# Taking turns between score and maximum matmuls within a slot of a fused attention kernel

## The diff under test

In TensorE's `body`, the iterations in which both steps are paired (0 to 5) already put score, maximum half, score, maximum half one after the other in each half of a slot. Now all iterations do so, except iteration 6, where step 6 is paired and step 7 is not; it keeps two scores and then two halves. Iterations -1 and 31 have only one of the two kinds. The order differs from before in iterations 7 to 30. The other engines' programs and the waits of each matmul group are the same.

```diff
                     for half in range(2):
                         for use in (first_chores, mid_chores)[half](g, n):
                             chore(g, pair, use)
-                        if paired(g) and paired(g + 1):
+                        if paired(g) and not paired(g + 1):
                             for k in range(2):
                                 score(g, pair, n, 2 * half + k)
+                            for k in range(2):
                                 max_scores(g, pair, 2 * n + half, k)
                             continue
-                        if has_b(g):
-                            score(g, pair, n, 2 * half)
-                            score(g, pair, n, 2 * half + 1)
-                        if has_max(g):
-                            max_scores(g, pair, 2 * n + half, 0)
-                            max_scores(g, pair, 2 * n + half, 1)
+                        for k in range(2):
+                            if has_b(g):
+                                score(g, pair, n, 2 * half + k)
+                            if has_max(g):
+                                max_scores(g, pair, 2 * n + half, k)
                     for t in pv_slots(g, n):
                         pv(g, pair, t)
```

## The computation

```python
x = x + attn(layernorm(x), Wq, bq, Wk, bk, Wv, bv, Wo, bo)   # softmax(q k^T / sqrt(8)) v
nodes = {-1: layernorm(x)}
for c in range(6):
    q = ew[c, 0] * (nodes[c - 1] @ We[eq] + be[eq])
    k = ew[c, 1] * (nodes[snode] @ We[ek] + be[ek])
    v = ew[c, 2] * (nodes[mid] @ We[ev] + be[ev])
    o = mha(q, k, v, Wq[c], Wk[c], Wv[c], Wo[c])             # 8 heads, softmax over 1024 keys
    nodes[c] = act_w[c] * o + q
x = x + layernorm(nodes[5], ln_g, ln_b)
```

## Baseline

| what | value |
|---|---|
| time, median of 3 runs (lowest to highest) | 3278.85 us (3277.76 to 3282.3) |
| profiled execution, its own time | 3271.45 us |
| span of its profile | 3269.7 us |
| TensorE matmul busy | 3080.4 us, 94% |
| VectorE busy | 2711.5 us, 83% |
| ScalarE busy | 2233.4 us, 68% |
| granted TensorE clock, mean over the span | 0.968 |

### Its profile

How to read it: one execution, slowest core, us unless ns; L and a number is a source line. 1 busy time by engine, 2 the same in 40 slices (tenths; PEclk the granted TensorE clock), 3 DMA queues, 4 the chain that set the end, 5 groups by cost and what they waited for, 6 DMA issues and landing times.

```text
span 3269.7 us, 96897 instructions
## 1 busy us (share of the span) xinstructions
PE 3080.4 (94%) x37357; PEld 1136.6 (35%) x37357; DVE 2711.5 (83%) x2626; ACT 2233.4 (68%) x4306; POOL 813.8 (25%) x698
## 2 busy tenths in 40 slices
PE   4799989999999999999999999999999999999994
PEld 3122222222333334334343443434334333433331
DVE  7889989898888888888888888888888888888841
ACT  0067777776777777767777776767767677777783
POOL 1212212323221222221122222122222112222223
PEclk7589999999999999999999999999999999999997
DMA  6312222343534453434454443545344445444211
GB/s 161 122 46 80 74 82 81 97 104 67 115 85 100 99 111 92 88 88 92 89 111 101 101 81 76 111 89 109 93 83 99 87 92 108 100 101 81 57 30 35
DMA packets 167223, 296.09 MB, mean 91 GB/s; under 512 B 36855, under 2 KB 67211, under 8 KB 166630
## 3 DMA queue, kind: packets, MB, share of 16 engines
q1 hardware_dynamic: 166780, 289.79, 39.3%
HBM read 193.17 MB, written 96.50 MB: 89 GB/s over the span
## 4 chain that ended last, share of the span: by engine, by line
PE 80%; DVE 11%; issue 6%; ACT 2%; POOL 0%; DMA 0%; DVEq 0%; ACTq 0%; POOLq 0%; SPq 0%
PE sc L813 24%; PE acc L844 23%; PE ring L824 22%; DVE mx L1231 9%; PE ring L758 6%; PE ring L776 2%; PE ring L792 2%; ACT probs L929 2%; PE ring L802 0%; ACT ctx_t L945 0%; DVE xhat L1206 0%; DVE q L1083 0%; DVE stats L1185 0%; DMA xt<-rest_t 0%; ACT xtok L907 0%
## 5 line engine op out<-in xcount | busy, mean ns | idle before, releaser
L929 ACT ACTIVATE probs<-sc 128x512 f32<-128x512 f32 x4096 | 2153.7, 602 | 807.0 <-PE sc L813 799.1
L1231 DVE TENSOR_REDUCE mx<-ring 128x1 f32<-128x1024 f32 x2048 | 2420.3, 1218 | 303.3 <-PE ring L824 298.8
L824 PE MATMUL ring<-k_aug,q_aug 96*32 96x512 bf16 (+1 forms) x13696 | 1280.0, 383 | 49.1 <-DVE mx L1231 36.7
L813 PE MATMUL sc<-q_aug,k_aug 99*32 99x512 bf16 (+1 forms) x13696 | 1259.1, 382 | 44.9 <-issue 29.0
L844 PE MATMUL acc<-probs,v_sb 128*32 128x512 f32 x8192 | 1068.8, 596 | 2.8 <-ACT ctx_t L945 1.8
L813 PEld LDWEIGHTS sc<-q_aug,k_aug 99*32 99x32 bf16 (+1 forms) x13696 | 386.6, 95 | 1165.7 <-ACT probs L929 916.6
L824 PEld LDWEIGHTS ring<-k_aug,q_aug 96*32 96x32 bf16 (+1 forms) x13696 | 391.0, 96 | 446.5 <-DVE mx L1231 167.7
L988 POOL TENSOR_TENSOR ctx_t<-ctx_t,rden_b 128x2048 f32<-128x2048 f32 x32 | 146.1, 4566 | 690.2 <-DMA rden_b<-rdens 690.2
L844 PEld LDWEIGHTS acc<-probs,v_sb 128*32 128x32 f32 x8192 | 230.3, 109 | 235.5 <-issue 46.3
L399 POOL CAST msp<-mx 128x32 bf16<-128x32 f32 x64 | 13.4, 209 | 1182.3 <-DVE mx L1231 1182.1
L1083 DVE TENSOR_SCALAR q<-ring,w_a 128x1024 f32<-128x1024 f32 x62 | 79.6, 1284 | 48.1 <-PE ring L758 48.1
(11 more groups left out here) (116 smaller groups left out, 963.5 us busy)
## 6 DMA issues: line engine op xcount, KB each, us to landing
k_aug<-parts_k SPq DMA_DIRECT2D x300, 128.0 KB
q_aug<-parts_q SPq DMA_DIRECT2D x300, 128.0 KB
parts_k<-ksp SPq DMA_DIRECT2D x32, 768.0 KB, 4.3
parts_q<-qsp SPq DMA_DIRECT2D x32, 768.0 KB, 3.6
resid<-q SPq DMA_DIRECT2D x32, 512.0 KB, 2.8
xv<-xt SPq DMA_DIRECT2D x32, 512.0 KB, 4.9
res_sb<-resid SPq DMA_DIRECT2D x32, 512.0 KB, 5.6
rden_b<-rdens SPq DMA_DIRECT2D x256, 64.0 KB, 2.3
```

What stands on the lines that cost most here:

```text
L813: last = pe.matmul(sc[m, i % 3, :], k_aug[rows, g % 2, h, 128 * kc + m.start:128 * kc + m.stop], q_aug[rows, g % 2, h, 512 * qh:512 * qh + ...
L824: last = pe.matmul(region[m, half, :], q_aug[rows, par, h, 128 * qb + m.start:128 * qb + m.stop], k_aug[rows, par, h, 512 * half:512 * hal ...
L929: act.activation(probs[:, n % PRING, score_head(g, j), :], sc[:, i % 3, :], ACT.Exp).then_inc(s["exp_done"], 1)
L1231: dve.tensor_reduce(mx[:, u // 32, u % 32 // 4, h:h + 1], region, AX.XY, ALU.max).then_inc(free, 1)
```

## Measured

New time over old: 1.0123, so slower.

The changed kernel takes 3317.68 us (median of 4 runs, 3317.22 to 3324.18) against 3278.31 us before (4 runs, 3276.07 to 3282.3): a ratio of 1.0123, with a 95% interval of 1.0106 to 1.0141. It is 39 us slower. The span of its profile is 3315.4 us (own time 3317.22 us).

What follows compares the result with a forecast made beforehand. TensorE was taken to bound the kernel, at 2.60 us per slot without a side job. A gain of 24 x 26 x 0.02 = 12.5 us, against a few us of ring waits, led to 3268 us, range 3257 to 3280.

Steps and rivals of the forecast that it cites:

- What it can win is TensorE's waiting: Iterations 7 to 30: the fourth score's wait for an exponential, 0.02 us per slot without a middle side job, vanishes; 12.5 us.
- VectorE's ring: The buffers for maximum tiles that VectorE empties; each tile is now claimed 0.22 us earlier, so maximum matmuls might wait.
- That fits.: The slot's second maximum tile comes free 3.28 us after the slot's start, before the new claim at 3.69.
- a few us: Cost in 2300 us if maximum matmuls' waits on VectorE, 3.3 us in 1000, double behind side jobs.
- The gain: 0.02 us in each of some 26 slots: Fourth score comes 0.22 us later, behind a maximum half needing no exponential; 24 x 26 x 0.02 = 12.5 us saved.
- The strongest way to slower: Too early ring claims put 0.05 us of waiting on VectorE into all 768 slots: 23 us, giving 3302 us.

## Afterwards

### Why the prediction was wrong

The forecast was 3268 us, faster, with 9 chances in 100 for slower; the measured time is 3317.68 us.

**What the reordering cost.** The main cause is that TensorE runs out of program. Its instructions come in blocks of 256, fetched during the run, and some blocks land too late because their transfers start behind bursts of data traffic. The block boundaries stand at the same instructions in both orders; in the new order the transfers start later, on average 3.1 us after TensorE enters the block before, instead of 1.8, and some 23 of 198 blocks were ready for less than 1.7 us, instead of 3. Of the 45 us that the two traces differ by, 31 lie in slots with such stalls (16 in the slot with the loop's end, where the gap grew from 2.5 to 3.0 us to as much as 4.3; 15 in slots 4, 22, 27 and 28). Not all of it is idle time: behind the gaps at the loop's end the granted TensorE clock falls to 0.5, for 37.5 us in all instead of 17.1, which is some 10 us of the loss by estimate. With the loads of the operands cut to about a quarter, the new order takes 3286.73 us against 3271.12 us of the old, so 39 us shrink to 15.6. And with the old order untouched but 80 instructions put ahead of the loop, which moves only the block boundaries in it, the kernel takes 3319.49 us: as slow as the changed one.

**The step that failed first: "What it can win is TensorE's waiting", with VectorE's ring as the only thing against it.** The prediction counted only waits that carry the name of another engine, and so put the supply of TensorE's own program at nothing, without a reason. The waits called "issue" stood in the trace of before (13.3 us in 1000, five times, 2.9 us at the longest); it does not mention them. The kernel before was close to the edge: blocks lay ready 5.7 us before use on average, but only 1.5 to 2.3 us behind the bursts.

**The ring: "That fits."** It fits in a plain slot, and the trace shows no wait there. The sum looked at no slot where something stands between two maximum tiles. In slots 1 and 20 a side job that is short for TensorE takes a ring buffer, so the maximum tile needs the one that VectorE is still reading; it already waited 0.17 us before, and now that it comes ahead of the second score it waits 0.41. In slot 9 VectorE is 0.54 us behind after a reciprocal. Three slots in 32 cost 24 x (2 x 0.24 + 0.21) = 17 us, where the prediction allowed "a few us".

**The gain: 0.02 us in each of some 26 slots.** The mechanism was right: the weight loads of scores that wait for an exponential fell from 867 to 231 in 1000 us. With turns taken in the second half of a slot only, ordinary slots are 0.015 to 0.025 us shorter, as forecast. With turns in both halves only about 0.006 remain; why was not tried. The term was 12.5 us, and 2.6 were measured over all slots without a loss of their own.

**The strongest way to slower** was named as ring claims that wait in every slot, 3302 us. The ring did wait, in three slots and not in all, and it is the smaller part.

**What stays open.** It is not known why the new order asks for blocks later: by 1.3 us with the full traffic, and by 1.1 us with less (1.7 instead of 0.6 us after the crossing). That it comes from TensorE's queue being held less often by exponentials is not shown. With the second half of a slot left in the old order, hold and all, the kernel still took 3324.07 us; and with the old order throughout and only the blocks shifted, 824 such holds in 1000 us did not keep blocks from coming late. A hold added to the changed order gave 3363.69 us, but that edit also changed the number of instructions in the loop, so it decides nothing.

### What to carry to other kernels

In a long loop whose program is streamed in during the run, an edit of the order can change when the blocks are asked for, and instructions added ahead of the loop move the block boundaries against the bursts of data traffic; here the second alone was worth 42 us, more than the change could win. Before an ordering change is judged, look for "issue" gaps that stand at a fixed distance from the loop's branch and see whether a burst ends just before them; a rerun with the traffic reduced separates the order's own price from this luck. And check a claim on a ring where side jobs or slow steps of the reader stand between two claims, not only in the plain slot.

### What the runs showed of the hardware

- TensorE's program came in 16 KB transfers, and the stalls inside the loop stood at a fixed residue of 256 instructions (208 in the changed kernel, 128 in the kernel before once 80 instructions were put ahead of its loop). The Trainium skill, page "Runtime: NRT & Kernel Launch", section "Instruction fetch mechanics", gives the same 16 KiB and 256 instructions, and says that a boundary's cost is "mostly hidden". The size agrees with the traces; hidden it was only while a block landed early enough: in the changed kernel's stalls the first instruction came 1.3 to 1.8 us after the landing.
- A transfer of a block took about 1.0 us in quiet stretches and 1.7 to 1.8 us in bursts; far more of the delay lies in its start, up to 8.6 us after the crossing, where without the bursts most start within 1 us in the old order.
- At the jump at the loop's end TensorE idled 2.5 to 3.0 us before, 2.4 to 4.3 us in the new order, and 2.2 to 2.6 us in the new order with less traffic (nine jumps each). The same section of the Trainium skill says that a taken branch to a block that is not at hand forces a fetch; the traces agree, and show that its price depends on what else is being moved.
- The granted TensorE clock fell to 0.5 for 3.4 or 6.8 us behind each of the nine jumps of the changed kernel (gaps of 2.4 to 4.3 us), and behind five of nine before (2.5 to 3.0 us); a group of four matmuls then took 0.43 us instead of 0.22.
